# Attention with a mixture of experts on one core: rests of q and k straight from PSUM, another order of stores ahead of the first maxima, and the last chain in two parts

### What is the reference?

```python
xn = layernorm(x)                                    # no weights
q, k, v = split(xn @ Wqkv + bqkv)                    # (4, 1024, 16 heads, 8)
scores = q @ k.T / sqrt(8) - slope[h] * abs(i - j)   # per head, 1024 x 1024
s = softmax(scores) @ v @ Wout + bout
xm = layernorm(xn) * gamma + beta
cw = top2(softmax(xm @ gate_w)), normalised
g = silu(sum_e cw[e] * (gelu(xm @ w1[e] + b1[e]) @ w2[e] + b2[e]) + xn)
out = x + s * g
```

### What was edited?

- ScalarE reads a q or k bank of PSUM once (the first part, bfloat16); VectorE reads the bank again and writes bank plus bias less the first part, the rest, in halves (`rests`). The factor HD^-0.5 of q is put on the weights once. The middle part is copied by ScalarE (`middle_parts`) and no more by VectorE.
- The rests of batch 0 come before the norm of batch 2; the norm of batch 3 moves from VectorE to ScalarE; the second variance comes after batch 1.
- Stores go in the order batch 0, 2, 3; then the bias rows, features and values of group 2 and the first maxima; then batch 1.
- Behind the last slot each step is done in two parts of 256 columns, and x plus gate times the output bias is made ahead (`prepare_rest`), so that a multiply and an add remain.

```diff
+            norm_apply(0)
             for n, (what, b, c) in enumerate(a_fills):
...
-                    nc.scalar.activation(xnT[b % 2][:, cols], src, ACT.Identity).then_inc(a_read, 1)
+                    nc.scalar.activation(xnT[b % 2][:, cols], src, ACT.Identity).then_inc(x_turned, 1)
+                    if c == 1 and b > 0:
+                        middle_parts(b - 1)
+                        if b in norm_after:
+                            norm_apply(norm_after[b])
                 else:
                     s = ("q", "k").index(what)
-                    bias, scale = ((bq_scaled[:, 0:1], HD ** -0.5), (bias_cols[:, rows + 1:rows + 2], 1.0))[s]
-                    if b >= 2 and c == 0:
-                        act.wait_ge((q_split, k_split)[s], b - 1)
-                    nc.scalar.activation(qk32[:, b % 2, s, cols], src, ACT.Identity, bias=bias, scale=scale)
-                    nc.scalar.activation(parts[b][s][:, 0, cols], src, ACT.Identity, bias=bias, scale=scale).then_inc(a_read, 1)
+                    bias = (bq_scaled[:, 0:1], bias_cols[:, rows + 1:rows + 2])[s]
+                    nc.scalar.activation(parts[b][s][:, 0, cols], src, ACT.Identity, bias=bias).then_inc(first_ready, 1)
+            middle_parts(B - 1)
...
-            def split(b):
-
-                for s in range(2):
-                    dve.wait_ge(a_read, a_place["qk"[s], b, 1] + 1)
-                    x = qk32[:, b % 2, s]
-                    nc.vector.tensor_tensor(x, x, parts[b][s][:, 0], ALU.subtract).then_inc(rest_ready, 1)
-                for s in range(2):
-                    dve.wait_ge(rest_ready, 2 * b + 1 + s)
-                    nc.vector.tensor_copy(parts[b][s][:, 1], qk32[:, b % 2, s]).then_inc(mid_ready, 1)
+            def rests(b):
+
+                for n, (c, s) in enumerate((c, s) for c in range(2) for s in range(2)):
+                    bank = ps[:, a_place["qk"[s], b, c] % A_BANKS, :]
+                    cols = slice(c * HALF, (c + 1) * HALF)
+                    bias = (bq_scaled[:, 0:1], bias_cols[:, E * CH + 1:E * CH + 2])[s]
+                    dve.wait_ge(first_ready, 4 * b + n + 1)
+                    if b >= 2:
+                        dve.wait_ge((q_split, k_split)[s], b - 1)
+                    nc.vector.scalar_tensor_tensor(out=qk32[:, b % 2, s, cols], in0=bank, scalar=bias,
+                                                   in1=parts[b][s][:, 0, cols], op0=ALU.add, op1=ALU.subtract
+                                                   ).then_inc(rest_ready, 1)
...
             norm_sums(2)
             norm_apply(1)
             norm_sums(3)
-            norm_apply(2)
-            norm_apply(3)
             for b in range(B):
-                split(b)
+                rests(b)
+                if b == 0:
+                    norm_shift(3)
+                    norm_apply(2)
                 if b == 0:
                     dve.wait_ge(late_in, 16 * LATE_LOADS)
                 for c in range(len(V_TILES)):
                     values(b, c)
-                if b == 0:
+                if b == 1:
                     second_variance()
...
+            store_parts(0)
+            sp.wait_ge(proj_stored[0], 16 * STORES)
+            for hg in range(2):
+                load_features(0, hg)
+            sp.wait_ge(v_stored[0], 16)
+            for hg in range(2):
+                load_values(0, hg)
+            store_parts(2)
+            store_parts(3)
+            sp.wait_ge(proj_stored[2], 16 * STORES)
+            sp.wait_ge(proj_stored[3], 16 * STORES)
+            load_bias_rows(slice(2, 4), rows_in)
+            load_features(0, 2)
+            load_values(0, 2)
+            load_maxima(0, 0, 0)
+            store_parts(1)
+            sp.wait_ge(proj_stored[1], 16 * STORES)
+            for tile in range(VT):
+                sp.wait_ge(v_stored[tile], 16 * (B // VT))
...
-            load_maxima(0, 0, 0)
-            load_bias_rows(slice(2, 4), rows_in)
-            load_features(0, 2)
-            load_values(0, 2)
...
+            def prepare_rest():
+
+                bout = bout_bc[:].unsqueeze(1).broadcast_to([P, GATE_TILES, D])
+                dve.wait_ge(gate_ready, GATES)
+                tt(picked[:, 0:HALF].rearrange("p (t d) -> p t d", d=D), xn2[:, END].rearrange("p (t d) -> p t d", d=D), bout,
+                   ALU.mult).then_inc(rest_step, 1)
+                dve.wait_ge(x_in[B - 1], 32)
+                dve.wait_ge(rest_step, 1)
+                tt(xn[:, END], xn[:, END], picked[:, 0:HALF], ALU.add).then_inc(rest_done, 1)
+
+            def last_output():
+
+                heads = slice((HG - 1) * GH * HD, HG * GH * HD)
+                o = [ps[:, part, 0:END_TILES * P].rearrange("p (t h c) -> p t h c", t=END_TILES, h=GH) for part in range(END_PARTS)]
+                r = [recip[:, 0, part * END_TILES:(part + 1) * END_TILES, :, 0:1] for part in range(END_PARTS)]
+                for part in range(END_PARTS):
+                    dve.wait_ge(end_turned, part + 1)
+                    v.reciprocal(r[part], o[part][:, :, :, VW + HD:2 * VW]).then_inc(end_recip, 1)
+                    dve.wait_ge(end_recip, part + 1)
+                    first = T - QT + part * END_TILES
+                    dst = attn[:, first:first + END_TILES, heads].rearrange("p t (h c) -> p t h c", c=HD)
+                    tt(dst, o[part][:, :, :, VW:VW + HD], r[part].broadcast_to([P, END_TILES, GH, HD]),
+                       ALU.mult).then_inc(end_normed, 1)
+                for part in range(END_PARTS):
+                    dve.wait_ge(attn_turned, part + 1)
+                    v.tensor_copy(attn_t[:, end_cols(part, END.start)], ps[:, S_BANK + part, 0:END_TILES * P]).then_inc(attn_copied, 1)
+                dve.wait_ge(rest_done, 1)
+                for part in range(END_PARTS):
+                    cols = end_cols(part, END.start)
+                    dve.wait_ge(end_ps, part + 1)
+                    tt(attn_flat[:, cols], ps[:, S_BANK + 2 + part, 0:END_TILES * P], xn2[:, cols], ALU.mult).then_inc(end_step, 1)
+                    dve.wait_ge(end_step, part + 1)
+                    tt(attn_flat[:, cols], attn_flat[:, cols], xn[:, cols], ALU.add).then_inc(result_ready, 1)
```

More of the change, by code:

```diff
@@ L200, in gated_attention_moe @@
         rstd = sb("rstd", [P, 2 * B, KT])
-        shift = sb("shift", [P, KT])
+        shift = sb("shift", [P, B, KT])
         power = sb("power", [P, T])
@@ L265, in gated_attention_moe, with reads_until @@
         a_place = {fill: n for n, fill in enumerate(a_fills)}
+        def reads_until(n):
+            x = sum(fill[0] == "x" for fill in a_fills[:n + 1])
+            return x if a_fills[n][0] == "x" else n + 1 - x
+        norm_after = {1: 3}
         def norm_tiles(a, b):
@@ L279, in gated_attention_moe @@
         var2_step, rstd2_ready, folded = sem("var2_step"), sem("rstd2_ready"), sem("folded")
-        a_ps, a_read = sem("a_ps"), sem("a_read")
+        a_ps, x_turned, first_ready = sem("a_ps"), sem("x_turned"), sem("first_ready")
+        scaled = sem("scaled")
         rest_ready, mid_ready = sem("rest_ready"), sem("mid_ready")
@@ L303, in gated_attention_moe @@
         gate_tanh, gate_ready = sem("gate_tanh"), sem("gate_ready")
+        rest_step, rest_done = sem("rest_step"), sem("rest_done")
+        end_copied, end_turned, end_recip, end_normed = (sem(f"end_{n}") for n in ("copied", "turned", "recip", "normed"))
+        attn_turned, attn_copied, end_ps, end_step = (sem(n) for n in ("attn_turned", "attn_copied", "end_ps", "end_step"))
         halved, result_step, result_ready, stored = sem("halved"), sem("result_step"), sem("result_ready"), sem("stored")
@@ L386, in gated_attention_moe @@
                 u_fills.take(*piece)
-        u_fills.take("output", OUTPUTS - 1)
-        u_fills.take("turn", B - 1, 1)
-        u_fills.take("multiply", B - 1, 1)
         t_at, u_at = t_fills.at, u_fills.at
@@ L394, in pair, with end_cols @@
             return S_BANK + 2 * (u % S_PAIRS)
+        END_PARTS = 2
+        END_TILES = QT // END_PARTS
+        def end_cols(part, at=0):
+            return slice(at + part * END_TILES * P, at + (part + 1) * END_TILES * P)
         def read_once(u):
@@ L490, in load_maxima, with store_parts @@
                                  ).then_inc(max_in[(2 * hg + qh) % 4], 16)
+            def store_parts(b):
+                k_first = 4 * (b + 1)
+                for s, n, done, count in ((0, 0, first_ready, k_first), (1, 2, first_ready, k_first),
+                                          (0, 1, mid_ready, 2 * b + 1), (1, 1, mid_ready, 2 * b + 2),
+                                          (0, 2, q_split, b + 1), (1, 0, k_split, b + 1)):
+                    sp.wait_ge(done, count)
+                    rows = [i for i, part in enumerate(QK_PARTS) if part[0] == n]
+                    src = parts[b][1][:, 0:len(rows)] if s else parts[b][0][:, n:n + 1].broadcast_to([P, len(rows), L])
```

(95 more changed lines are left out.)

### What did one profiled run look like?

One profiled execution on the slowest core, in us unless ns is written; L12 is line 12 of the kernel. 1 busy time (PEld: TensorE's weight loads), 2 busy tenths in 40 slices (PEclk: granted clock), 3 DMA queues, 4 the chain that ended last, 5 costly groups with the idle time before them and its releaser, 6 DMA issues.

```text
span 933.1 us, 28140 instructions
## 1 busy us (share of the span) xinstructions
PE 871.8 (93%) x11264; PEld 499.4 (54%) x11265; DVE 787.8 (84%) x1149; ACT 683.6 (73%) x1421; POOL 248.2 (27%) x256
## 2 busy tenths in 40 slices
PE   4866999998999999999999999899999999999996
PEld 2523444443454444445444444499999944444453
DVE  7988999997999999999999999844444499998773
ACT  4700888785888888888888888855555588877873
POOL 5771000002777200000000000022222267777300
PEclk9955999998999999999999999999999999998998
DMA  9997803037825032130303123022222151111051
GB/s 206 295 383 287 131 22 71 3 71 270 221 77 124 24 73 40 34 72 4 70 5 72 31 44 70 22 67 66 65 66 65 52 116 35 33 40 48 4 141 43
DMA packets 55471, 83.08 MB, mean 89 GB/s; under 512 B 9665, under 2 KB 32742, under 8 KB 55254
## 3 DMA queue, kind: packets, MB, share of 16 engines
q1 hardware_dynamic: 45192, 52.96, 24.0%
q0 software_dynamic: 9680, 28.26, 9.2%
q10 hardware_dynamic: 490, 0.29, 0.1%
HBM read 46.55 MB, written 34.93 MB: 87 GB/s over the span
## 4 chain that ended last, share of the span: by engine, by line
PE 74%; DVE 15%; DMA 4%; SPq 3%; issue 2%; POOL 1%; ACT 1%; DVEq 0%; ACTq 0%
PE ps L1199 26%; PE ps L1150 17%; DVE row_max L926 9%; PE ps L1128 9%; PE ps L1290 7%; PE ps L1299 7%; PE ps L1113 5%; SPq L466 3%; DVE w_sb L794 1%; DMA k_dram<-attn 1%; DMA qf<-max_dram 1%; DMA max_dram<-max_rows 1%; PE ps L1219 1%; PE ps L1283 1%; PE ps L1174 1%
## 5 line engine op out<-in xcount | busy, mean ns | idle before, releaser
L673 ACT ACTIVATE work<-ps 128x512 f32<-128x512 f32 x1024 | 555.3, 595 | 124.0 <-PE ps L1113 81.0
L926 DVE TENSOR_REDUCE row_max<-ps 128x1 f32<-128x1024 f32 x512 | 612.9, 1220 | 33.3 <-PE ps L1113 23.7
L1128 PE MATMUL ps<-kf,qf 60*128 60x512 bf16 (+4 forms) x1536 | 345.3, 321 | 16.4 <-DVE attn L785 8.2
L1150 PE MATMUL ps<-qf,kf 63*128 63x512 bf16 (+4 forms) x1536 | 338.5, 311 | 9.7 <-DMA qf<-max_dram 9.2
L1199 PE MATMUL ps<-work,vg 128*32 128x256 f32 x4096 | 330.0, 394 | 3.9 <-issue 3.4
L1150 PEld LDWEIGHTS ps<-qf,kf 63*128 63x128 bf16 x1536 | 92.0, 94 | 218.6 <-ACT work L673 178.6
L1113 PE MATMUL ps<-ahead_sb,diag 64*128 64x64 f16 x2560 | 194.2, 191 | 0.0
L1113 PEld LDWEIGHTS ps<-ahead_sb,diag 64*128 64x128 f16 x2560 | 160.3, 96 | 47.5 <-issue 3.9
L601 POOL DMA_DIRECT2D slot_y<-slot_out x71 | 38.4, 541 | 399.0 <-DVE slot_out L1039 398.8
L1128 PEld LDWEIGHTS ps<-kf,qf 60*128 60x128 bf16 x1536 | 106.5, 95 | 51.1 <-DVE row_max L926 22.8
L718 ACT ACTIVATE work<-ps,bias_cols 128x128 f32<-128x128 f32 x284 | 81.2, 368 | 61.9 <-PE ps L1290 61.9
(11 more groups left out here) (155 smaller groups left out, 469.2 us busy)
## 6 DMA issues: line engine op xcount, KB each, us to landing
qf<-q_dram SPq DMA_DIRECT2D x64, 192.0 KB, 5.2
kf<-k_dram SPq DMA_DIRECT2D x32, 192.0 KB, 6.0
vg<-v_dram SPq DMA_DIRECT2D x16, 384.0 KB, 7.4
slot_x<-picked POOLq DMA_DIRECT2D x1, 4608.0 KB, 15.3
slot_in<-slot_x SPq DMA_DIRECT2D x71, 64.0 KB, 1.8
slot_y<-slot_out POOLq DMA_DIRECT2D x71, 64.0 KB, 1.8
xn<-in_L_attn_x SPq DMA_DIRECT2D x8, 512.0 KB, 6.5
w_sb<-in_L_ffn_w POOLq DMA_DIRECT2D x2, 2048.0 KB
```

What stands on the lines that cost most here:

```text
L673: nc.scalar.activation(probs[:, slot % 2, h], ps[:, t % T_BANKS, :], ACT.Exp).then_inc(exp_done, 1)
L926: reduce(row_max[:, r % 2, h, qt % QT:qt % QT + 1], ps[:, pair(u):pair(u) + 2, :].rearrange("p b q -> p (b q)"), AX.X, ALU.max).then_inc(s ...
L1128: i = mm(bank[:, a - first:z - first], q[:, BEFORE if past else AFTER, :], kf[rows, hg, h // 2, a:z], start=n == 0, stop=n == len(parts_of ...
L1150: i = mm(bank[:, a - first:z - first], keys, qf[rows, hg, h // 2, AFTER if past else BEFORE, a:z], start=n == 0, stop=n == len(parts_of) - ...
```

### How long did it take before?

| what | before |
|---|---|
| time, median of 3 runs | 933.48 us (932.45 to 936.99) |
| profiled execution | 934.83 us, its span 933.1 us, granted clock 0.964 |
| busy in the span | PE 871.8 us (93%), DVE 787.8 (84%), ACT 683.6 (73%), POOL 248.2 (27%) |
| chain that ended last | PE 74%, DVE 15%, DMA 4%, SPq 3% |
| first store of a part of batch 1 issued | 44.59 us |
| bias rows of one pair of groups | 2 loads of 192 KB and 2 of 120 KB |
| ACT, L664 and L665, first 100 us | 32 copies of 128x512 from PSUM, about 0.70 us each |
| DVE, L794, first 100 us | 8 subtractions of 128x1024, 1.2 to 3.1 us each |
| PE from 100 to 120 us | busy 10.00 of 10.00 us, twice |

### What was expected?

Transfers were taken to bound the front, up to the first scores, and a chain of whole steps the end: 933.5 - 4.2 - 2.3 = 927.0 us, taken as 926.8, range 922.0 to 931.5.

### Faster or slower?

About level: a run takes 0.49% more time than it did.

| | before | after |
|---|---|---|
| time, median of 11 runs | 933.21 us (931.27 to 936.99) | 938.55 us (934.03 to 941.4) |
| ratio to before, 95% interval | | 1.0049 (1.0032 to 1.0066) |
| profiled execution, its span | 934.83 us, 933.1 us | 940.32 us, 938.5 us |
| first scores with maxima (TensorE, in the timeline) | 91.58 us | 98.04 us |
| last copy of the attention's output starts | 923.25 us | 930.60 us |

The kernel became about 0.5% slower; forecast were 926.8 us and a gain. The two traces differ in three stretches: up to the first scores with maxima +6.46 us, from there to the last copy 832.56 for 831.67 us, +0.89 us, and from the last copy to the end 7.90 for 9.85 us, -1.95 us. The sum is 5.4 us, which is 938.5 less 933.1.

A forecast was written before the change was run, and what follows sets the result against it.

The forecast's parts named there:

- What limits this stage: From 40 us until the last parts land, full DMA engines set the end; first scores follow the maxima's return, at 92.8 us.
- Batch 1 stored later lets the last parts land 7.6 us sooner: Path to the first maxima: batch 1's parts (3.1 MB at 415 GB/s) leave it, -7.6 us.
- The loads ahead of the maxima cost 6.9 us and a bubble of 1 us: Same queue: group 2's loads (2.8 MB) add 6.9 us, waiting for batches 2 and 3 about 1 us.
- The queue is back at the stores 4.5 us sooner: Front: shorter work on q and k, batch 0's parts leaving before batches 2 and 3's norms, give about -4.5 us.
- The running maxima start 6 us sooner: Front: the running maxima start sooner by about 6 us and don't end last.
- The end: Chain from 923.25 to 930.42 us: two parts make it about 4.9 us for 7.2, so -2.3 us.
- The strongest way to the other side, 935 us: Queue waits for batches 2 and 3; transfers lose 4.5 us and some 5 more: 935 us; slower given 0.05.

### Why was the prediction wrong?

**Main cause.** The change was forecast to gain 6.7 us and lost 5.3 us (938.55 for 933.21 us). The time was lost in front of the first maxima. The change puts eleven loads for group 2 of the heads (2.2 MB) ahead of the 12 KB write that carries the first maxima, in the same queue. From the landing of the last stored part to the first scores that need the maxima it took 4.8 us before (86.77 to 91.58 us) and 19.9 us after (78.13 to 98.04 us): 15.1 us more, against 8.6 us won by sooner landing. Of the 15.1 us the loads make 11.1; the other 4.0 are the wait for maxima and for TensorE's work on them, which don't come sooner because the parts do. The difference is the 6.5 us by which everything behind starts later; the end gives 2.0 us back. With those loads moved ahead of the maxima in the old kernel, and every batch stored where it was, the time rose from 933.43 to 948.06 us (ratio 1.0158); with the new order of the queue alone put into the old kernel it rose from 933.95 to 941.69 us (ratio 1.0075); with the maxima put ahead of the loads in the changed kernel it was 932.49 us (ratio 0.9976 to the old kernel's 933.95).

**What limits this stage: right, up to a bound.** The prediction had it that transfers, and not the engines, set the start of the attention, and both chains of waits run through them. It took that start from a row at 92.82 us, though the first scores with maxima began at 91.58 us in the timeline; that shifts both kernels alike and changes no sum. The bound is TensorE's work for the running maximum, which ended at 87.3 to 87.4 us before and after the change: with the maxima put ahead of the loads the first scores came at 86.92 us, right behind it and without a wait. So of the 8.6 us by which the last parts landed sooner the start could have gained at most 4.7 us (91.58 less 86.92).

**Batch 1 stored later lets the last parts land 7.6 us sooner: right.** With the new order of the queue alone put into the old kernel they landed at 78.98 us for 86.77 us, 7.8 us sooner.

**The loads ahead of the maxima cost 6.9 us and a bubble of 1 us: wrong, and this is the step that turned the sign.** They cost the start of the scores 11.1 us: 98.04 us behind them, 86.92 us with the maxima ahead of them. The sum took 2.8 MB at the 415 GB/s that the stores reached. The bytes were over-counted (2.2 MB), and the rate was that of another kind of transfer: these loads ran at 136 and 167 GB/s with the DMA engines just as full (share 0.97 and 0.99). The trace of the kernel before already had that rate: from 95 to 100 us, with the same loads under way, it shows 138 GB/s at a share of 0.98. The 2.2 MB and the write behind them took 16.7 us from the last parts' landing, where 2.8 MB were to take 6.9. The SyncE queue spent 4.9 of these us on issuing eleven transfers, for which the sum had nothing; the transfers ran meanwhile (share 0.81 from 78 to 83 us), so what the issuing costs by itself is not shown. What they displace is a write that alone lands in 1.4 us; behind them it took 11.8 us. With the four loads of bias rows taken out from ahead of it, in a single execution, the write landed 10.0 us behind the last parts in place of 16.7, so both sorts of loads have a share. That a small transfer waits for what lies ahead is shown by these landings. The Trainium skill, DMA: Bandwidth & Descriptors, section Queues, rings and completion order, says that on each DMA engine the descriptors of a ring are consumed in ring order; the trace agrees, with 11.76 us for 12 KB behind the loads and 1.36 us without them.

**The queue is back at the stores 4.5 us sooner: half of it.** The first store behind batch 0's was issued at 42.32 us in place of 44.59, 2.3 us sooner, and with the old order put back into the changed kernel the last store landed 2.2 us sooner. The loads of batch 0's features did begin 3.5 us sooner (32.63 for 36.11 us), but the queue then spent 9.7 us on them and the values, for 8.5 before; why is not shown. VectorE's norm of batch 2 took 5.78 us where the change puts it, for 2.21 before, but the store at 42.32 us was issued right behind the last of those loads, so the norm did not hold it. With the new order and the new work together the last parts landed 8.6 us sooner, where the two apart gave 7.8 and 2.2.

**The running maxima start 6 us sooner: wrong.** Their first reduction started at 54.04 us, for 54.09 before. VectorE had finished its other work earlier, but the values of batch 3 go into a tile that must first be stored for batch 1, and that store landed at 50.9 us in both kernels; VectorE sat idle for 4.9 us, for 1.7 before.

**The end: right.** Forecast were 2.3 us, the traces show 2.0 us, and the new end alone put into the old kernel took the time from 933.43 to 931.55 us (ratio 0.9978, 0.9960 to 0.9996). The sum's own terms were a little too good: the chain from the last copy to the last sum, priced at 4.9 us for 7.2, took 5.68 for 7.17, and the other 0.46 us came from a smaller last store, which the sum did not have. That the two met so near 2.3 is in part luck.

**The strongest way to the other side, 935 us: right in its sign, not in its reason.** It named a queue that waits for batches 2 and 3. When the queue came to their stores, the transfers were full (share 1.05 from 40 to 50 us), so there was no such hole; the time went behind the last of them, into the loads.

**Open.** With the old order the changed kernel took 931.90 us (ratio 0.9988, 0.9971 to 1.0005), where the new end alone took 931.55 us. The 2.2 us that its trace shows at the start of the attention don't appear in the timed runs as a gain of the new work on q and k; whether there is one is not settled. Nor is it settled why the loads move a third of the bytes of the stores at full DMA share; the loads of features and of bias rows write into at most 60 partitions each, where the stores read 128, and no run here varied that. And putting off batch 1 has a price of its own that only shows once the maxima come in time: with the maxima first, the second round's maxima waited 7.3 us for the late stores and TensorE idled 4.9 us, so that kernel, at 932.49 us, gained about 6 us on the changed one and not the 11 us by which its attention started sooner.

### What carries over to other kernels?

Where a small transfer is what everything waits for, price what stands ahead of it in its queue from the first issue to the landing, by the rate of the same kind of transfer (2.2 MB took 16.7 us here, of which the queue spent 4.9 on issuing, about 0.45 us each); a DMA share of 1 tells nothing of the rate, which was 415 GB/s for one kind and 136 to 167 for another. Moving work off the path by reordering a queue must be summed for all that moves up as well as for what moves back. And where an engine's work gets shorter, look at which wait stands behind it: here it was a store that landed at the same time, so the running maxima ended at the same time too and bounded what the sooner stores could give.

### What did the runs show of the hardware?

The norm's operation on VectorE (128x128, float32, from and to SBUF) has a median of 342 ns in the changed kernel, and a slowest of 2162 ns:

```profile
L796 DVE TENSOR_SCALAR xn<-xn,moments,rstd x16: 159/342/2162, 13.4 to 27.9; 128x128 f32<-128x128 f32 x16
```

The eight of batch 2 run from 22.43 to 28.2 us, and GpSimd has two subtractions of 128x1024 from 23.65 to 27.86 us, 4.21 us in all, 2.1 us each:

```profile
22.43 5.78 DVE L796 TENSOR_SCALAR xn<-xn,moments,rstd 128x128 f32<-128x128 f32 x8
23.65 4.21 POOL L590 TENSOR_TENSOR work<-w_sb,work 128x1024 bf16<-128x1024 f32 x2 [2.53 <-ACT work L682]
```

Two of the eight took 2.16 us each, begun at 23.7 and 25.79 us; the others took 0.34 us. In the kernel before the eight of batch 2 ran from 18.60 to 20.81 us and took 2.21 us, and those of batch 3, with GpSimd idle, took 2.14 us:

```profile
18.60 2.21 DVE L755 TENSOR_SCALAR xn<-xn,moments,rstd 128x128 f32<-128x128 f32 x8
21.11 2.14 DVE L755 TENSOR_SCALAR xn<-xn,moments,rstd 128x128 f32<-128x128 f32 x8 [0.30 <-POOL rstd L555]
```

Each of the two slow ones is as long as one of GpSimd's operations. ScalarE was at work on SBUF too, from 22.51 us, while the first of the eight still took 0.34 us. The Trainium skill, SBUF — State Buffer, section SBUF: two separate sides, says that a port pair which VectorE (in some of its modes) and GpSimd share is held for a whole instruction, and the other blocks fully; the trace agrees, with 5.78 us in place of 2.21. So moving an SBUF operation in time on VectorE cost it 3.6 us here though its work is the same.
